# One-core sequence block with a quantised projection: W2's split, the first chunk's input projections, slots 8 to 10 and the second norm's buffer rearranged

**Profiler page.** One profiled execution on the slowest core, in us unless ns is written; L12 is line 12 of the kernel. 1 busy time (PEld: TensorE's weight loads), 2 busy tenths in 40 slices (PEclk: granted clock), 3 DMA queues, 4 the chain that ended last, 5 costly groups with the idle time before them and its releaser, 6 DMA issues.

```text
span 889.0 us, 12129 instructions
## 1 busy us (share of the span) xinstructions
PE 814.8 (92%) x3914; PEld 649.0 (73%) x3914; DVE 672.8 (76%) x1357; ACT 486.3 (55%) x862; POOL 370.0 (42%) x534
## 2 busy tenths in 40 slices
PE   5587777787999999999999999999999999999998
PEld 4465556555778787877888888887777777888886
DVE  6678988988689797979787887878888886543441
ACT  5466666676465566667565656656555555512211
POOL 3887876564344343535244442432222223112210
PEclk9788898897999999999999999999999999999999
DMA  8222221221021122202222211111111111121211
GB/s 285 72 77 101 84 94 61 106 67 53 24 72 48 71 73 71 72 24 72 72 72 72 71 48 48 49 48 48 48 48 48 48 48 48 48 95 66 78 72 47
DMA packets 18708, 61.11 MB, mean 69 GB/s; under 512 B 1939, under 2 KB 3030, under 8 KB 18646
## 3 DMA queue, kind: packets, MB, share of 16 engines
q1 hardware_dynamic: 18596, 60.32, 19.4%
q10 hardware_dynamic: 50, 0.01, 0.0%
HBM read 43.55 MB, written 16.78 MB: 68 GB/s over the span
## 4 chain that ended last, share of the span: by engine, by line
PE 62%; DVE 17%; issue 8%; ACT 7%; POOL 5%; DMA 0%; DVEq 0%; ACTq 0%; POOLq 0%
PE bank L1194 12%; PE bank L1196 12%; PE bank L1195 12%; PE bank L1241 4%; PE bank L1188 4%; PE bank L1181 3%; PE bank L1174 3%; ACT normed L606 2%; PE bank L1313 2%; PE bank L1314 2%; DVE z L1102 2%; PE bank L1319 2%; DVE bn_w L905 2%; DVE xr L932 2%; PE bank L1359 2%
## 5 line engine op out<-in xcount | busy, mean ns | idle before, releaser
L1194 PE MATMUL bank<-w_hi,x_hi 128*128 128x512 f32 x512 | 211.1, 412 | 0.0
L1196 PE MATMUL bank<-w_hi,x_lo 128*128 128x512 f32 x512 | 202.9, 396 | 0.0
L1195 PE MATMUL bank<-w_lo,x_hi 128*128 128x512 f32 x512 | 202.2, 395 | 0.0
L463 POOL TENSOR_TENSOR rstd<-var,minus_half 128x4 f32<-128x4 f32 x72 | 77.2, 1073 | 190.9 <-DVE var L925 190.8
L932 DVE TENSOR_TENSOR xr<-bank,xr 128x512 f32<-128x512 f32 x128 | 86.5, 690 | 80.7 <-PE bank L1196 80.5
L446 POOL TENSOR_TENSOR rstd_w<-var_w,minus_half 128x1 f32<-128x1 f32 x64 | 49.5, 773 | 213.3 <-DVE var_w L912 211.9
L606 ACT ACTIVATE normed<-bank,shift,rstd 128x128 f32<-128x128 f32 x288 | 107.6, 466 | 29.9 <-POOL shift L465 29.2
L1196 PEld LDWEIGHTS bank<-w_hi,x_lo 128*128 128x128 f32 x512 | 96.5, 188 | 23.5
L1195 PEld LDWEIGHTS bank<-w_lo,x_hi 128*128 128x128 f32 x512 | 96.9, 189 | 19.8
L749 ACT ACTIVATE ff_hi<-bank,par 128x512 fp32r<-128x512 f32 x88 | 60.8, 691 | 91.6 <-PE bank L1319 90.5
L1194 PEld LDWEIGHTS bank<-w_hi,x_hi 128*128 128x128 f32 x512 | 96.5, 188 | 19.5
(11 more groups left out here) (149 smaller groups left out, 1603.9 us busy)
## 6 DMA issues: line engine op xcount, KB each, us to landing
xr<-in_L_attn_x_dram SPq DMA_DIRECT2D x36, 512.0 KB, 4.2
out_dram<-xr SPq DMA_DIRECT2D x32, 512.0 KB, 2.9
xin<-in_L_attn_x_dram SPq DMA_DIRECT2D x26, 512.0 KB, 3.2
xr<-in_L_ffn_w_ortho_dram SPq DMA_DIRECT2D x8, 512.0 KB, 3.5
xr<-n_L_ffn_base_packed_dram SPq DMA_DIRECT2D x8, 256.0 KB, 3.8
xr<-in_L_attn_W_dram SPq DMA_DIRECT2D x1, 1024.0 KB, 5.2
z<-in_L_attn_Win_dram SPq DMA_DIRECT2D x1, 512.0 KB, 7.5
normed<-in_L_attn_Wout_dram SPq DMA_DIRECT2D x1, 512.0 KB, 6.2
```

The source lines that it names most:

```text
L463: nc.gpsimd.tensor_tensor(rstd[:, i, :], var[:, i, :], minus_half[:, :], ALU.pow).then_inc(rstd_ready[i], 1)
L1194: mm(ps, hi, w_h, start=first, stop=False)
L1195: mm(ps, hi, w_l, start=False, stop=False)
L1196: return mm(ps, lo, w_h, start=False, stop=last)
```

**Old kernel.**

| what | value |
|---|---|
| time, median of 3 | 888.01 us (887.7 to 888.51) |
| the profiled execution: its time, its span | 890.78 us, 889.0 us |
| TensorE matmul busy | 814.8 us (92%) |
| VectorE busy | 672.8 us (76%) |
| ScalarE busy | 486.3 us (55%) |
| GpSimd busy | 370.0 us (42%) |
| chain that ended last | PE 62%, DVE 17%, issue 8%, ACT 7%, POOL 5% |
| mean granted TensorE clock | 0.969 of full speed |
| 100 to 150 us: PE, DVE, ACT, POOL busy | 41.55, 42.66, 32.20, 36.65 us, clock 0.86 |
| 200 to 220 us: PE, DVE, ACT, POOL busy | 14.52, 17.77, 13.10, 9.03 us, clock 0.83 |
| 240 to 260 us: PE, DVE, ACT, POOL busy | 19.21, 11.39, 12.49, 6.30 us, clock 1.00 |
| 500 to 600 us: PE, DVE, ACT, POOL busy | 99.66, 82.10, 59.75, 38.75 us, clock 1.00 |
| one norm write of a 128x1024 tile on ScalarE (L597) | 1252 ns, mean of 32 |

**Task.**

```python
def reference(x, ...):                       # x: (2, 2048, 1024) fp32, DIM 128, DFF 512, DEPTH 4
    u = layernorm(x)                         # over 1024 features
    h = u @ Win.T + bin                      # 1024 -> 128
    for l in range(4):
        y = silu(layernorm(h, ln1_w[l], ln1_b[l]))
        y = sconv(y, p[l], last_conv[l])     # real part of a causal convolution with powers of a complex p
        h = h + y * sc_lin[l]
        y = layernorm(h, ln2_w[l], ln2_b[l])
        h = h + silu(y @ W1[l].T + b1[l]) @ W2[l].T + b2[l]
    x = x + layernorm(h, lnl_w, lnl_b) @ Wout.T + bout      # 128 -> 1024
    w = dequant4(base_packed, scales) + w_ortho             # 1024 x 1024
    return x + layernorm(x) @ w.T
```

**Patch.**

1. The split of W2: ScalarE makes W2_hi before the four activations of the MLP instead of at the slot's end, and VectorE makes W2_rest behind the mixer's last operation instead of at the slot's end.
2. Win for the tiles 10 to 17 is computed tile by tile (128 columns), each in the next slot's place at the end of a filling slot ("win_behind"), instead of by pairs in two halves around a slot's boundary. Tiles 8 and 9 stay a pair, at the end of slot 1. Tile 17 goes in slot 10.
3. The transposes of the weight tiles move behind the token transposes of the next mixer. In slot 9 the middle's transposes move ahead of the next MLP's token transposes, and GpSimd's bias addition for tile 0 goes from slot 8 to slot 9. In slot 10 the back begins with a half in which the products with x_lo stand last, and VectorE takes the mixer's statistics before x_lo.
4. xhat has a buffer of its own. ScalarE writes it before the MLP's activations from slot 10 on, without the wait for the mixer, and in slot 9 right behind them.

```diff
-        xhat = z[:, :, :].rearrange("p a t -> p (a t)")
+        xhat = sb("xhat", [P, V])[:, :]
...
@@ gpsimd
+                if n == MID:
+                    bias(mid)
                 if g is not None:
                     root(2, g)
...
-                if n + 1 == MID:
-                    bias(middle_of(n + 1))
...
@@ scalar
+            def norm_middle(mid):
+                if mid > 0:
+                    bw, kw = TURN["middle", mid - 1, 1]
+                    act.wait_ge(filled[bw], kw + 1)
+                norm_w(1, mid, xhat, xr[:, mid % 4, :])
...
-                if filling(n) and win_of(n) is not None:
-                    win_out(win_of(n))
+                if win_behind(n - 1) is not None:
+                    win_out(win_behind(n - 1))
...
+                if mid is not None and not filling(n):
+                    norm_middle(mid)
+                if n in CONVERT:
+                    for i in range(LAYERS):
+                        b, k = TURN["prep", "W2", i]
+                        act.wait_ge(drained[b], k + 1)
+                    nc.scalar.activation(W2_hi[:, CONVERT[n], :, :], W2T[:, CONVERT[n], :, :],
+                                         ACT.Copy).then_inc(W2_hi_ready, 1)
...
+                if mid is not None and filling(n):
+                    norm_middle(mid)
                 if g is not None and filling(n):
                     normalise(2, g, n)
-                if mid is not None:
-                    if m is not None:
-                        act.wait_ge(mixed, m + 1)
-                    if mid > 0:
-                        bw, kw = TURN["middle", mid - 1, 1]
-                        act.wait_ge(filled[bw], kw + 1)
-                    norm_w(1, mid, xhat, xr[:, mid % 4, :])
+                if n == MID:
+                    middle_out(mid)
...
-                if n in CONVERT:
-                    for i in range(LAYERS):
-                        b, k = TURN["prep", "W2", i]
-                        act.wait_ge(drained[b], k + 1)
-                    nc.scalar.activation(W2_hi[:, CONVERT[n], :, :], W2T[:, CONVERT[n], :, :],
-                                         ACT.Copy).then_inc(W2_hi_ready, 1)
...
@@ vector
+                if n == BACK:
+                    stats(0, m)
...
-                if m is not None:
+                if m is not None and n != BACK:
                     stats(0, m)
...
-                    if mid is not None and mid > 0:
-                        b, k = TURN["middle", mid - 1, 1]
-                        dve.wait_ge(filled[b], k + 1)
...
+                if n in CONVERT:
+                    convert(n)
                 if c is not None and split_ff(c):
                     ff_lo(c, 2)
...
-                if n in CONVERT:
-                    convert(n)
...
@@ tensor
+            def first_half(bk):
+                b, k = TURN["back", bk, 0]
+                cols = slice(0, HALF)
+                claim("back", bk, 0)
+                pe.wait_ge(x_hi_ready, 1)
+                for q in range(KH):
+                    mm(bank[b][:, :], x_hi[:, bk % 2, q, :], w_hi[:, q, cols], start=q == 0, stop=False)
+                    mm(bank[b][:, :], x_hi[:, bk % 2, q, :], w_lo[:, q, cols], start=False, stop=False)
+                middle_done(bk)
+                for q in range(KH):
+                    mm(bank[b][:, :], x_lo[:, bk % 2, q, :], w_hi[:, q, cols], start=False, stop=False)
...
-                for q in range(q0, q1):
-                    last = mm(bank[b][:, 0:2 * P], WinT[:, q, :], xT[:, q, :], start=(q == 0), stop=(q == K - 1))
+                at = f % 2 * P
+                for q in range(K):
+                    last = mm(ps[:, 0:tiles * P], WinT[:, q, :], xT[:, q, at:at + tiles * P], start=(q == 0),
+                              stop=(q == K - 1))
...
-                if filling(n) and win_of(n) is not None:
-                    win(win_of(n), KH, K)
...
-                        if j == FT - 1 and w is not None and w > 0:
-                            weight_transpose(w)
+                        if n == MID and j == FT - 1:
+                            middle(mid)
...
-                if w == 0:
+                if w is not None:
                     weight_transpose(w)
...
-                if filling(n) and filling(n + 1) and win_of(n + 1) is not None:
-                    win(win_of(n + 1), 0, KH)
+                if win_behind(n) is not None:
+                    win(win_behind(n))
```

More of the change, by code:

```diff
@@ L76, in win_of, with win_behind, win_tiles, win_key @@
     def win_of(n):
-        done = fronts_of(n - 1) if n > 1 else []
-        return done[-1] // 2 if done and done[-1] % 2 == 1 else None
+        done = fronts_of(n - 1) if n >= BACK else []
+        return done[-1] - win_tiles(done[-1]) + 1 if done and done[-1] % 2 == 1 else None
+    def win_behind(n):
+        return fronts_of(n)[0] if 0 < n < MID else None
+    def win_tiles(f):
+        return 1 if TILES_PER_CHUNK + 2 <= f < TILES_PER_CHUNK + BACK else 2
+    def win_key(f):
+        return ("Win", f if win_tiles(f) == 1 else f - f % 2)
     def middle_of(n):
@@ L137, in sequence_block @@
             take(FF1, ("mlp features", c))
-        if win_of(n) is not None and filling(n):
-            take(ACC, ("Win", win_of(n)))
         if mid is not None:
             take(PAIR1, ("Wout", mid, 0))
-            take(ACC, ("Wout", mid, 1))
+            take(PAIR0 if n == MID else ACC, ("Wout", mid, 1))
         if m is not None and n > 0:
@@ L146, in sequence_block @@
             take(PAIR1, ("back", bk, 1))
-        if win_of(n) is not None and not filling(n):
+        if win_of(n) is not None:
             take(ACC, ("Win", win_of(n)))
@@ L156, in sequence_block @@
             if n <= 0 and f % 2 == 1:
-                take(ACC, ("Win", f // 2))
+                take(ACC, ("Win", f - 1))
             if f == R:
@@ L174, in sequence_block @@
             take(FF1, ("mlp features", 0))
+        if win_behind(n) is not None:
+            take(ACC, ("Win", win_behind(n)))
         for i, what in enumerate(PREP.get(n, []) if n != 1 - AHEAD else []):
@@ L612, in front_out @@
                 act.wait_ge(filled[b], k + 1)
-                if f % 2 == 0 and f >= 2:
-                    bw, kw = TURN["Win", f // 2 - 1]
+                if f >= 2:
+                    bw, kw = TURN[win_key(f - 2)]
                     act.wait_ge(filled[bw], kw + 1)
@@ L630, in prep_out, with win_out @@
                     prep_hi_ready if (what, i) in SPLIT else drained[b], 1)
-            def win_out(pair):
-                i = pair * 2 // R
-                b, k = TURN["Win", pair]
+            def win_out(f):
+                i, width = f // R, win_tiles(f) * P
+                b, k = TURN["Win", f]
                 act.wait_ge(filled[b], k + 1)
-                if pair == 0:
+                if f == 0:
                     bp, kp = TURN["params", 1]
@@ L641, in win_out @@
                     act.wait_ge(mixed, STAGES_PER_CHUNK * (i // BATCH - 1) + i % BATCH + 1)
-                at = pair * 2 % R * P
-                nc.scalar.activation(h_in[:, i % BATCH, at:at + 2 * P], bank[b][:, 0:2 * P], ACT.Identity,
+                at = f % R * P
+                nc.scalar.activation(h_in[:, i % BATCH, at:at + width], bank[b][:, 0:width], ACT.Identity,
                                      bias=col("bin")).then_inc(drained[b], 1)
@@ L675, in front_step @@
                         normalise(1, 0, 1)
-                    win_out(f // 2)
+                    win_out(f - 1)
                 if f == TILES_PER_CHUNK - 1:
@@ L703, in mlp_input, with middle_out @@
                                      scale=col("ln2_w", layer(c))).then_inc(drained[b], 1)
+            def norm_middle(mid):
[3 more added lines that the diff above has]
+                norm_w(1, mid, xhat, xr[:, mid % 4, :])
+            def middle_out(mid):
+                for u in range(2):
+                    b, k = TURN["middle", mid, u]
+                    act.wait_ge(filled[b], k + 1)
+                    if mid >= 2 and u == 0:
+                        bw, kw = TURN["back", mid - 2, 1]
+                        act.wait_ge(filled[bw], kw + 1)
+                    nc.scalar.activation(x_hi[:, mid % 2, u * KH:(u + 1) * KH, :].rearrange("p k t -> p (k t)"),
+                                         bank[b][:, :], ACT.Copy).then_inc(x_hi_ready, 1)
             for n in SLOTS:
@@ L736, in _ @@
                         front_step(f)
-                if (c is None or not split_ff(c)) and not filling(n) and win_of(n) is not None:
+                if mid is not None and not filling(n):
[6 more added lines that the diff above has]
+                                         ACT.Copy).then_inc(W2_hi_ready, 1)
+                if (c is None or not split_ff(c)) and win_of(n) is not None:
                     win_out(win_of(n))
@@ L772, in _ @@
                         norm_ahead(f)
[L773 to L781, removed]
+                if mid is not None and n > MID:
```

(38 more changed lines are left out.)

**Estimate beforehand.** TensorE was taken to bound full slots from slot 10, a loop through VectorE, GpSimd and ScalarE the filling ones. Gains of 4.5 (W2's split), 1 (slot 10), 2 (slot 9) and 1 us (slots 1 to 8) sum to 8.5: 879.5 us, between 874 and 885.5.

**Effect.** Change in run time: -0.88%.

The changed kernel takes 881.77 us, median of 6 runs (879.12 to 882.1). The kernel before took 888.1 us in the same sessions (887.7 to 890.29), so the ratio is 0.9912, 95% interval 0.9893 to 0.9931.

The account below looks back on a forecast made before the run.

Parts of the forecast that it names:

- the projections by tile bring little: Slots 1 to 8: the half leaving the slot's beginning ran beside ScalarE's yn writes; with moved weight transposes, 1 us counted.
- xhat ahead of ff_hi: Full slots: xhat would end near 505.7 us, where ff_hi started at 505.06, 0.65 us late, covered by TensorE's back products.
- the strongest way to a slower kernel: About 22 full slots with an MLP: back products don't cover 0.65 us each, 14 us against 8.5, near 893.5 us.
- W2's split: TensorE's four waits for x_lo, 4.9 us in all: both halves of the split fall into waits, 4.5 us taken back.
- Slots 9 and 10: Slot 9: the middle's transposes go into the wait for h, 2 us; slot 10: one norm write leaves its end, 1 us.
- xhat's own buffer: End of slot 10: it takes one norm write, about 1.25 us, out of the waiting chain, gaining 1 us.

**Why the forecast of the total held and two of its steps did not.**

The change made the kernel faster by 0.88% (888.1 to 881.77 us), and 879.5 us had been forecast. That the total was close was luck: errors of about 8 us on each side nearly cancelled. By the traces, which differ by 9.1 us where the medians differ by 6.3, slots 1 to 10 gained some 8.6 us more than forecast, and the full slots lost about 7.9 us that were forecast as nothing. (A slot is counted here from ScalarE's write of y, the silu of the mixer's normalised input, to the next such write.)

**The main cause.** Most of the gain lies in slots 3 to 10, while the pipeline fills: 154.1 us before and 139.2 after, 14.9 us. In these slots TensorE had waited 3.8 to 4.0 us at the end of slots 2, 4 and 6 for the normalised tile (2.3 us in slots 3, 5 and 7), and behind the long wait it ran the next slot's first matmuls at the lower of its two clock levels (in slot 7 a granted clock of 0.53 over the 7.3 us behind a wait of 3.98 us; eight transposes in 1.91 us instead of 1.03). The change put useful work into that wait: one tile's projection (1.95 us) and the weight tile's transposes (1.04 us). The wait behind them fell to 0.9 to 1.4 us at the ends of slots 2 to 8, and the granted clock of slots 7, 8 and 9 rose from 0.87, 0.89 and 0.87 to 1.00. The kernel before with 28 spare transposes added in four of these waits, which compute nothing, became 0.32% faster (ratio 0.9968, 0.9952 to 0.9985), and its slots 3 to 8 took 97.91 us in its profile instead of 103.39, at a granted clock of 1.00 instead of 0.90: the clock alone. Both of those executions favour the gain; by medians it is 3.5 us, by the ratio 2.8. The changed kernel with the weight transposes put back took 885.82 us, 0.44% more; in slots that had the same clock in both profiles their old place cost only 0.01 and 0.26 us, and in slots 6 and 7, where the clock was 0.91 instead of 1.00, the kernel lost 1.6 and 1.7 us. With the projections moved from the wait to the start of the next slot it took 892.94 us, 11.2 us more. These numbers overlap and don't add up, since each of the moves also changes the clock. Slots 3 to 8 of the changed kernel took 94.75 us, 3.2 us less than with the spare transposes, so the clock is not all of the 8.6 us gained there. The rest fits the half projections that left the chain at the slots' beginnings; the pairs in two halves were not put back by themselves, so that part is argued.

The Trainium skill, "TensorE: Matmul & The Clock Gate", section "HAM oscillation — how this bites in real kernels", describes the same pattern in a kernel whose bursts are separated by waits for a DMA: each burst starts at the lower clock. The traces here agree for the long waits, which are for ScalarE in place of a DMA (3.98 us of wait, then a granted clock of 0.53), and the 28 spare transposes show that even work whose result nobody uses keeps the clock up.

**The step that failed, small side: "the projections by tile bring little, 1 us for slots 1 to 8".** It asked only what the moved work cost where it stood, and found that ScalarE's yn writes covered it. It did not ask what TensorE does after an idle stretch of 4 us, though the profile before had a granted clock of 0.86 for 100 to 150 us and of 0.83 for 200 to 220 us. From y of slot 1 to y of slot 9 the traces show 7.1 us, and that is net of a loss of 1.8 us in slot 1, where the pair of tiles 8 and 9 now goes in one piece in front of the next mixer's features. That piece takes 5.49 us of the chain that ended last, where such a pair takes 3.62 us at full clock.

**The step that failed, large side: xhat ahead of ff_hi would be 0.65 us late, "which TensorE's back products should cover".** The size was right, the cover was not. The lateness went through ff to ff_rest, and TensorE waited for the first ff_rest 0.50 us where it had waited 0.26; a second, smaller delay came at the fourth. Full slots without a projection became up to 0.6 us longer (22.43 us from 21.82), thirteen in all. Slots with a projection did not (25.34 us with xhat ahead or behind); there TensorE is busy in slot 12 for all of the 25.34 us, which fits that the projection's matmuls cover the delay. With xhat moved behind the activations, nothing else changed, the kernel took 872.44 us, 9.3 us less. The forecast named this as the strongest way to a slower kernel and priced it at 14 us over 22 slots; it happened in 13, and the gain in the filling slots outweighed it.

**W2's split, 4.5 us forecast.** Right in mechanism and nearly in size: with the split put back alone the kernel took 884.89 us, 3.1 us more by medians, 3.6 us by the ratios and 4.7 us by the profiles, and TensorE's waits for x_lo came back as 4.1 us. Part of it was not foreseen: the VectorE operation itself became shorter, 0.69 instead of 1.23 to 2.14 us, where it no longer runs beside GpSimd's bias addition.

**Slots 9 and 10, 3 us forecast besides the split.** Measured 6.3 us with about 0.8 of the split in slot 10, so 5.5. Slot 9 gained 3.6 us, in which the clock again took part (0.87 to 1.00; the middle's transposes took 1.74 us before and 1.09 after): with the 28 spare transposes alone, at 0.92, slot 9 was 1.25 us shorter. Slot 10 gained 2.7 us; its projection shrank from a pair (3.62 us) to one tile, because the other tile's had gone into an earlier wait. That was in the diff and had no term in the sum. Writing xhat early had no part in it: with the write behind the activations slot 10 took 24.34 us, against 24.33. What xhat's own buffer brought, forecast as 1 us, was not tried by itself. How the 5.5 us divide between the order in slot 9, the new first half of the back and the clock was not tried.

**What to carry to other kernels.**

A long wait of TensorE can cost twice, once itself and once in the clock of what follows it, so work that can go anywhere belongs in the longest waits and not beside other work. When an operation is moved ahead of another on an engine "because it idles there", compare when its input arrives with when the idle time ends: here the input came only 0.6 us before the end of a 3.2 us wait, and the 1.25 us operation pushed the pipeline by the rest in the thirteen slots where TensorE had no other work to cover it. And when the forecast names a danger with a size and a cover, the cover needs rows of its own, here the 0.26 us that TensorE already waited for ff_rest.

**What the runs showed of the hardware.**

- Waits far shorter than 4 us can bring the lower clock, and the length of the wait alone does not decide it. Behind waits of 2.23 and 0.69 us the next matmuls ran at the lower level (eight transposes in 1.91 us); behind 0.92 and 0.77 us they ran at the full one (1.04 us). But behind 1.10 and 0.77 us, at the end of slot 3 of the changed kernel, the first product of the MLP took 0.80 us and the clock fell, and at the end of slot 2, behind the same two waits, it took 0.50 and the clock stayed. Slot 6 with the same instructions in it took 15.14 us at 1.00 in one kernel (the changed one) and 16.37 us at 0.90 in another (xhat behind the activations): 1.2 us for the clock.
- Over the 41 executions of the kernel before beside the experiments, those with a mean granted clock of 0.974 or more took 886.58 to 888.73 us, and those with 0.971 or less 889.0 to 892.26 us.
- Sixteen spare transposes in each of four waits brought a ratio of 0.9981 (0.9961 to 1.0001), twenty-eight 0.9968.
- A VectorE subtraction with both inputs in SBUF took 2.11 to 2.14 us while GpSimd added 128x1024 numbers in SBUF, and 0.69 us elsewhere; a subtraction of the same size with one input in PSUM took 0.69 us inside such an addition (x_lo at 222.10 us of the kernel before, the addition from 221.49 for 2.36 us). GpSimd's own 2.4 us did not change. The Trainium skill, "SBUF — State Buffer", section "Who interferes with whom", has this rule: VectorE with two SBUF inputs contends with a GpSimd instruction that reads SBUF; with at most one, outside the 2-port modes, it doesn't. The traces agree, by these durations.
- A projection of 128 columns costs TensorE 0.12 us per matmul instruction and one of 256 columns 0.23 (16 in 1.95 us, 16 in 3.62 us), at full clock. Two tiles one by one therefore take 3.90 us instead of 3.62; the weight loads of one tile (1.86 us) ran beside its matmuls.
